# First expert layer's weights split into two fp16 parts in the attention layer in front, not in the routing

## The chip, the cores and the metric

The kernel runs on one core of a Trainium2 chip. The core has a tensor engine (PE, with its weight loads PEld), a vector engine (DVE), a scalar engine (ACT), GpSimd (POOL) and a queue engine for transfers (SP). Each engine takes its own instructions in the order in which they were written, and semaphores hold an instruction back until another engine has reached a count. The metric is the device time of one execution in microseconds (us).

## The reference, cut to what matters

A block of eight layers works on `x` of 32 x 128 tokens x 128 channels (float32), with a residual connection around each. The first two are meant here:

```
x = x + L0_xattn(ctx, ctx, layernorm(x))        # one-head attention, 120 keys for each batch row
x = x + L0_ffn(layernorm(x))                    # 8 experts, every token goes through all of them

L0_ffn(x):
    router = softmax(x @ w_router); gate = softmax(x @ w_gating / 0.1)
    cw = router * gate; cw = cw / (sum(cw) + 1e-9)
    h_e = silu(x @ w_gate[e]) * (x @ w_up[e])   # w_gate, w_up: 8 x 128 x 512
    out = sum_e cw[e] * (h_e @ w_down[e])       # w_down: 8 x 512 x 128
```

## The kernel before, in words

The layers follow one another as stages, each a block of instruction lists, one list an engine, with a barrier of all engines at its end. Two stages matter.

`one_head("L0")` is the attention. It goes over the 32 batch rows in eight turns of four, as a software pipeline: step `s` runs from 0 to 10, and in one step turn `s` is normalised, transposed and projected, turn `s-1` gets its scores and its softmax, turn `s-2` is multiplied with the values and projected out, and turn `s-3` is added to `X`. In the code below the engines' lists for one step are written out one after the other. ACT takes in step `s`: `PT` of turn s-2 (L356), `xnT` of turn s (L362), the four Exp of turn s-1 (L370), `OT` (L378), `kT` (L387), `qT` (L389). DVE takes: the addition to `X` of turn s-3 (L424), the row maximum of turn s-1 (L435), its negation (L437), the normalisation of turn s+1 (L401), the statistics of turn s-3 (L444), reciprocal and product of the softmax (L450, L452), `V` of turn s (L459), and two passes over the mask of the next attention layer (L551, L553). SP loads the context of turn `t` and, behind it, the three weight matrices of expert `t` (`load_expert`), so that the eight experts arrive during the eight turns.

`experts("E0")` is the expert layer. Its first half, the routing, goes over eight turns of 512 tokens: DVE normalises (L702), PE transposes (L775), ACT copies to `xs` (L673), PE multiplies with the router (L780), DVE fetches the logits (L716). ACT and DVE also split the tokens into a high and a low fp16 part (L675, L712). In the same turns the weights of one expert are split: ACT writes the high part, 256 * w rounded to fp16, of a 128 x 1536 block (L664), and DVE the low part, 256 * w minus the high part (L707). The second half multiplies with all experts.

The split is done in place. In `arena` the loaded expert `e` lies one block further up than its split form, so the split of expert `e` overwrites the loaded weights of expert `e-1`. Therefore the high part of expert `e` waits until the low part of expert `e-1` is written (semaphore `w_low`, L663), and each low part waits for its own high part (`w_high`, L706).

Of the kernel before, what the change touches and what calls it, by code (L numbers as in the profile page):

```python
# [78 lines left out]
class Core:  # L79


    def __init__(self, nc, ctx, ins, outs):
        self.nc, self.ins, self.outs = nc, ins, outs

        def sb(name, shape, dt=F32):
            return ctx.enter_context(nc.sbuf_tensor(name, shape, dt))

        self.X = sb("X", [S, B, D])
        self.stat = sb("stat", [S, B, 2])
        self.stats6 = sb("stats6", [S, B, 6])  # L90
        self.norm_work = sb("norm_work", [S, 2, B])
        self.rstd = sb("rstd", [S, B])
        self.small = sb("small", [128, SMALL_WIDTH])
        self.arena = sb("arena", [128, 3 * F0 * (E + 1)])
        self.ident16 = sb("ident16", [128, 128], BF16)
        self.ones_row = sb("ones_row", [1, S])
        self.wide = sb("wide", [128, 12288])
        self.psum = ctx.enter_context(nc.psum_tensor("banks", [128, 8 * 512], F32))
        self.bank = [self.psum[:, i * 512:(i + 1) * 512] for i in range(8)]
        self.raw_by_key = sb("raw_by_key", [KEYS, B], I32)  # L100
        self.by_key_in = ctx.enter_context(nc.semaphore("by_key_in"))
        self.fold, self.selector = sb("fold", [128, 32]), sb("selector", [128, 8, 128], BF16)
        self.ones16 = sb("ones16", [128, 128], BF16)
        self.blank = self.wide[:, 11520:11520 + ROW]
        self.blank_made = ctx.enter_context(nc.semaphore("blank_made"))
        self.blanked = ctx.enter_context(nc.semaphore("blanked"))
        self.by_expert = nc.dram_tensor("by_expert", (E * B * S + TILE, ROW), F32).ap()
        self.results = nc.dram_tensor("results", (2 * B * S, D), F32).ap()
        self.rest_in = ctx.enter_context(nc.semaphore("rest_in"))
        self.apart = ctx.enter_context(nc.semaphore("apart"))  # L110
        self.arena_in = ctx.enter_context(nc.semaphore("arena_in"))
        self.wide_in = ctx.enter_context(nc.semaphore("wide_in"))
        self.w1_in = sb("w1_in", [128, 36, 32])
        self.w1_sem = ctx.enter_context(nc.semaphore("w1_in_sem"))
        self.arena2_in = ctx.enter_context(nc.semaphore("arena2_in"))
        self.inner = self.wide[:, 0:B * D].rearrange("p (b d) -> p b d", b=B)
        self.w3_in = sb("w3_in", [128, 3, F0])
        self.w3_sem = ctx.enter_context(nc.semaphore("w3_in_sem"))
        self.masks_made = ctx.enter_context(nc.semaphore("masks_made"))
        self.masks_logged = ctx.enter_context(nc.semaphore("masks_logged"))  # L120
        self.seq_mask, self.seq_shut = self.wide[0:B, 11776:11776 + KEYS], self.wide[0:B, 12032:12032 + KEYS]
        self.seq_in = ctx.enter_context(nc.semaphore("seq_in"))
        self.seq_log = nc.dram_tensor("seq_log", (B, KEYS), F32).ap()
# [102 lines left out]
class Turn:  # L226
# [6 lines left out]
    def runs(self, k):  # L233
        return self.own if k >= 0 else self.before
# [50 lines left out]
def one_head(c, n, masked, scale):  # L285
# [8 lines left out]
    with ExitStack() as ctx:  # L294
# [50 lines left out]
        def _(act):  # L345
# [4 lines left out]
            for s in range(TURNS + 2):  # L350
# [29 lines left out]
                if runs(t):  # L380
                    act.wait_ge(k_done, t + 1)
                    if t:
                        act.wait_ge(s_done, t)
                    if masked:
                        nc.scalar.activation(kT[:, :], K_BANK[:, 0:WK], ACT.Identity, bias=c.w("L1_bk")).then_inc(kT_made, 1)
                    else:
                        nc.scalar.activation(kT[:, :], K_BANK[:, 0:WK], ACT.Copy).then_inc(kT_made, 1)  # L387
                        act.wait_ge(q_done, t + 1)
                        nc.scalar.activation(qT[:, :], Q_BANK[:, :], ACT.Identity, bias=c.w("L0_bq")).then_inc(q_made, 1)  # L389

        @block.vector
        def _(dve):
# [26 lines left out]
            for s in range(TURNS + 3):  # L419
# [41 lines left out]
                t = s - 3  # L461
                if runs(t) and not masked:
                    mask_for_layer1(c, dve, t)
            if not masked:
                seq_mask_for_layer1(c, dve)

# [79 lines left out]
def mask_for_layer1(c, dve, turn):  # L546

    v, part = c.nc.vector, slice(turn * (QUAD * KEYS), (turn + 1) * (QUAD * KEYS))
    shut, cell = c.wide[:, 0:3840], c.wide[:, 3840:7680]
    dve.wait_ge(c.wide_in, 32)  # L550
    v.tensor_scalar(shut[:, part], cell[:, part], 0.0, MINUS_INFINITY, ALU.is_le, ALU.mult).then_inc(c.masks_made, 1)  # L551
    dve.wait_ge(c.masks_made, turn * 2 + 1)
    v.tensor_scalar(cell[:, part], cell[:, part], LEAST, None, ALU.max).then_inc(c.masks_made, 1)  # L553
# [48 lines left out]
X_UP, W_UP, H_UP = 16.0, 256.0, 4.0  # L602


def experts(c, n, second):


# [8 lines left out]
    with ExitStack() as ctx:  # L616
# [5 lines left out]
        def sem(name):  # L622
            return take(f"{n}_{name}")
# [15 lines left out]
        xs_made = Tally(sem("xs_made"), 1)  # L639
        x_high = Tally(sem("x_high"), 1)  # L640
        x_low = Tally(sem("x_low"), 1, 2)
        w_high = Tally(sem("w_high"), 1)
        w_low = Tally(sem("w_low"), 1, 1)
        routed = Tally(sem("routed"), 1, 2)
        logits_made = Tally(sem("logits_made"), 1, 2)
        powers, weighed = sem("powers"), sem("weighed")
# [3 lines left out]
        with nc.Block() as block:  # L650
# [5 lines left out]
            @block.scalar  # L656
            def _(act):
                rstd_on_scalar(c, act, shifted, rooted)
                act.wait_ge(c.arena2_in if second else c.arena_in, 16 * (1 + E if second else 3 * E))
                with act.Fori(0, TURNS // 2) as i:  # L660
                    for k in range(2):
                        turn = i * 2 + k
                        wait_apart(act, w_low.sem, w_low.at(turn, -1), c.apart)  # L663
                        nc.scalar.activation(W_flat[:, bass.ds(turn * (2 * cols), cols)], loaded[:, bass.ds(turn * cols, cols)],  # L664
                                             ACT.Copy, scale=W_UP).then_inc(w_high.sem, 1)
                        act.wait_ge(turned.sem, turned.at(turn, 0))
                        act.wait_ge(routed.sem, routed.at(turn, -2))
                        act.wait_ge(x_low.sem, x_low.at(turn, -2))
# [22 lines left out]
            @block.vector  # L691
            def _(dve):
                rstd_on_vector(c, dve, shifted, rooted)
                for t in (x_low, w_low, logits_made):
                    dve.sem_inc(t.sem, t.credit)

                def run(s, parity, first, second_half):
# [5 lines left out]
                                                    c.rstd[:, bass.ds(at, 1)], ALU.subtract, ALU.mult).then_inc(normed.sem, 1)  # L703
                    if second_half:
                        turn, k = s - 1, 1 - parity
                        dve.wait_ge(w_high.sem, w_high.at(turn, 0))  # L706
                        nc.vector.scalar_tensor_tensor(out=W_flat[:, bass.ds(turn * (2 * cols) + cols, cols)],  # L707
                                                       in0=loaded[:, bass.ds(turn * cols, cols)], scalar=W_UP,
                                                       in1=W_flat[:, bass.ds(turn * (2 * cols), cols)],
                                                       op0=ALU.mult, op1=ALU.subtract).then_inc(w_low.sem, 1)  # L710
                        dve.wait_ge(x_high.sem, x_high.at(turn, 0))
                        nc.vector.scalar_tensor_tensor(out=XT[:, 1, bass.ds(turn * TOK, TOK)], in0=xs[:, k, :], scalar=X_UP,  # L712
                                                       in1=XT[:, 0, bass.ds(turn * TOK, TOK)],
# [1845 lines left out]
```

## Time and profile before

| | us |
|---|---|
| timed runs | 1966.37, 1970.20, 1970.53 |
| median of them | 1970.20 |
| the profiled execution | 1966.78 |
| its span in the trace | 1965.0 |
| `one_head("L0")`: first DVE row to last DVE row | 11.86 to 78.2 |
| routing of `experts("E0")`: first DVE row to the last logits | 79.13 to 112.9 |

The span runs from the first to the last instruction; 1.8 us of the profiled execution lie outside it. The two stages above take some 100 us of it, and the second half of the expert layer begins at 120.45.

### The profile page before, as it was taken

What the parts mean: (1) busy time and instruction counts of PE and PEld (TensorE: products, weight loads), DVE (VectorE), ACT (ScalarE), POOL (GpSimd) and SP (SyncE); (2) the same over time, 40 slices, a digit from 0 to 9 for tenths busy, and PEclk for the clock granted to TensorE, in tenths of its full rate; (3) what the DMA queues carried; (4) which work ended last, traced back from release to release, by engine and by line L of the source; (5) the groups of instructions that cost most, each with busy time, mean ns of one, the idle gap of its engine ahead of it and who ended that gap; (6) DMA issues with size and microseconds to landing.
All of it is one profiled execution on the core that took longest, in us unless ns stands there. A gap on an engine that the chain in (4) does not pass through costs nothing. (4 is left out here: it accounts for less than half of the span.)

```text
span 1965.0 us, 47525 instructions
## 1 busy us (share of the span) xinstructions
PE 1564.3 (80%) x17091; PEld 1013.5 (52%) x17098; DVE 1476.6 (75%) x3615; ACT 1191.9 (61%) x2318; POOL 148.8 (8%) x164
## 2 busy tenths in 40 slices
PE   6779999999999755078999899973199569999465
PEld 4546666666665532035666466653088436665233
DVE  6778777787787668877777689966299676666678
ACT  4565555555555538847777587752089556665376
POOL 0000000000000000000000000006656400000000
PEclk9879999999999868589999899985599889999755
DMA  7249600000000200000012000001122310000000
GB/s 281 50 99 200 95 0 0 0 0 0 0 0 0 76 6 1 0 7 17 13 30 71 1 3 3 2 2 44 60 65 78 106 44 12 7 12 2 1 12 32
DMA packets 74972, 70.26 MB, mean 36 GB/s; under 512 B 8672, under 2 KB 65890, under 8 KB 74411
## 3 DMA queue, kind: packets, MB, share of 16 engines
q1 hardware_dynamic: 70063, 57.47, 12.0%
q0 software_dynamic: 4544, 8.47, 1.3%
q8 instruction: 113, 1.85, 0.4%
q10 hardware_dynamic: 192, 1.98, 0.2%
q14 instruction: 60, 0.49, 0.1%
HBM read 40.16 MB, written 28.66 MB: 35 GB/s over the span
## 5 line engine op out<-in xcount | busy, mean ns | idle before, releaser
L917 PE MATMUL banks<-E_XT,arena 128*128 (+1 forms) x1536 | 374.5, 380 | 7.8 <-ACTq L837 7.8
L847 ACT ACTIVATE E_H<-E_h 128x512 f16<-128x512 f32 x256 | 161.3, 630 | 225.0 <-DVE E_h L875 225.0
L875 DVE SCALAR_TENSOR_TENSOR E_h<-banks,E_act_out 128x512 f32<-128x512 f32 x256 | 176.3, 689 | 108.5 <-ACT E_act_out L856 104.4
L937 PEld LDWEIGHTS banks<-arena,E_H 128*128 128x128 f16 x3072 | 186.7, 98 | 76.2 <-DVE E_H L881 30.8
L937 PE MATMUL banks<-arena,E_H 128*128 128x128 f16 x3072 | 213.4, 219 | 8.3 <-DVE E_H L881 8.3
L917 PEld LDWEIGHTS banks<-E_XT,arena 128*128 128x128 f16 x1536 | 140.0, 98 | 130.3 <-ACTq L837 7.9
L1978 DVE TENSOR_REDUCE X_neg_max<-banks 128x8 f32<-128x960 f32 x128 | 148.0, 1157 | 45.9 <-PE banks L2159 45.6
L881 DVE SCALAR_TENSOR_TENSOR E_H<-E_h,E_H 128x512 f16<-128x512 f32 x256 | 174.4, 681 | 0.0
L856 ACT ACTIVATE E_act_out<-banks 128x512 f32<-128x512 f32 x256 | 148.4, 580 | 0.0
L1885 ACT ACTIVATE X_PT<-banks 120x1024 f32<-120x1024 f32 x64 | 65.6, 1025 | 56.1 <-PE banks L2178 56.0
L1631 PE MATMUL banks<-wide,G_WT_down 128*128 128x512 f32 x48 | 23.6, 633 | 80.2 <-DVE wide L1586 80.2
L1071 POOL DMA_INDIRECT results<-wide,E_xt x78 | 80.7, 1035 | 60.7 <-ACT wide L1133 40.6
L2197 PE MATMUL banks<-X_PT,X_V 120*32 120x128 f32 x2048 | 82.5, 279 | 2.3 <-ACT X_negT L1874 1.3
L1882 ACT ACTIVATE X_PT<-banks,X_shut_by_key 120x1024 f32<-120x1024 f32 x64 | 71.4, 1115 | 17.7 <-PE banks L2178 15.6
L1978 DVE TENSOR_REDUCE F_neg_max<-banks 128x8 f32<-128x1024 f32 x64 | 77.9, 1217 | 1.0 <-PE banks L2159 0.9
L2086 PE MATMUL banks<-X_halves,small 128*128 128x480 f16 (+1 forms) x256 | 71.8, 379 | 3.7 <-DVE X_halves L1941 3.6
L899 DVE SCALAR_TENSOR_TENSOR X<-banks,E_tmp,X 128x128 f32 (+1 forms) x256 | 71.7, 342 | 1.1 <-PE banks L937 1.1
L1885 ACT ACTIVATE F_PT<-banks 128x1024 f32<-128x1024 f32 x64 | 65.9, 1030 | 7.8 <-PE banks L2178 7.6
L2113 PE MATMUL banks<-small,X_OT 128*128 128x128 f32 x256 | 53.9, 292 | 17.5 <-ACT X_OT L1890 16.8
L2217 PE MATMUL banks<-ident 128*128 128x512 bf16 x108 | 35.6, 432 | 36.4 <-PEq L144 36.4
L1117 ACT ACTIVATE E_g<-banks,small 128x256 f32<-128x256 f32 x156 | 61.8, 500 | 0.0
L1329 PE MATMUL banks<-E_H,arena 128*128 128x256 f16 x468 | 58.8, 274 | 2.5 <-DVE E_H L1249 0.9
(412 smaller groups left out, 3566.0 us busy)
## 6 DMA issues: line engine op xcount, KB each, us to landing
by_expert<-wide SPq DMA_DIRECT2D x1, 16770.0 KB, 95.5
E_xt<-by_expert SPq DMA_DIRECT2D x39, 130.0 KB, 2.2
wide<-results SPq DMA_DIRECT2D x8, 512.0 KB, 4.8
L_ctxT<-in_ctxT SPq DMA_DIRECT2D x16, 240.0 KB, 3.1
X_ctxT<-in_ctxT SPq DMA_DIRECT2D x16, 240.0 KB, 2.6
X<-in_x SPq DMA_DIRECT2D x4, 512.0 KB, 4.8
arena<-in_L_ffn_w_gate SPq DMA_DIRECT2D x8, 256.0 KB, 3.6
arena<-in_L_ffn_w_up SPq DMA_DIRECT2D x8, 256.0 KB, 4.0
```

The lines of the kernel that those rows point to most:

```text
L847: nc.scalar.activation(H[:, u % 2, 0, :], h[:, u % 2, :], ACT.Copy, scale=H_UP).then_inc(h_high.sem, 1)
L856: nc.scalar.activation(act_out[:, t % 2, :], c.bank[t % 2][:, :], ACT.Silu, scale=1 / (X_UP * W_UP)).then_inc(acted.sem, 1)
L875: nc.vector.scalar_tensor_tensor(out=h[:, t % 2, :], in0=c.bank[2 + t % 2][:, :], scalar=1 / (X_UP * W_UP), in1=act_out[:, t % 2, :], op0= ...
L881: nc.vector.scalar_tensor_tensor(out=H[:, u % 2, 1, :], in0=h[:, u % 2, :], scalar=H_UP, in1=H[:, u % 2, 0, :], op0=ALU.mult, op1=ALU.subtract
L899: last = nc.vector.scalar_tensor_tensor(out=Xb, in0=c.bank[6 + e % 2][:, b * D:(b + 1) * D], scalar=factor[:, bass.ds(first + b, 1), e % E ...
L917: last = nc.tensor.matmul(bank[:, :], W[:, e, w_part, at:at + 128], XT[:, x_part, bass.ds(turn.i * TOK, TOK)], start=(k == 0), stop=(k == 2))
L937: last = nc.tensor.matmul(c.bank[6 + e % 2][:, b * D:(b + 1) * D], H[:, u % 2, h_part, b * S:(b + 1) * S], W[:, e % E, w_part, D_COLS + f ...
L1071: nc.gpsimd.indirect_dma_start(c.results, bass.IndirectOffsetOnAxis(xt[:, t % XBUF, k, D:D + 1].bitcast(I32), 0), y[:, t % 2, k, :], None, ...
L1885: nc.scalar.activation(PT[:, u % 2, :], ST_BANKS[0:NK, :], ACT.Exp).then_inc(exped.sem, 1)
L1978: nc.vector.tensor_reduce(neg_max[:, :], by_head.rearrange("q i (g k) -> q i g k", g=GROUPS), AX.X, ALU.max, negate=True).then_inc(maxed.s ...
L2086: last = nc.tensor.matmul(dst[:, 0:width], spread[:, 2 * k + half, g, :], halves[:, k, half, 0:width], start=(half == 0), stop=(half == 1))
L2197: last = nc.tensor.matmul(OT_BANK[32 * g:32 * g + 32, i * S:(i + 1) * S], V[:, slot.place(u), b, GROUPS * slot.rows(u, i)[0] + g, :], PT[: ...
```

## The change

`experts` loses both instructions of the weight split with their waits, and ACT's wait for all weight loads at its start. `one_head` gains them for the layer L0: ACT writes the high part of expert `s-2` as its last instruction of step `s` (`expert_high`), DVE the low part of expert `s-3` as its last instruction of step `s` (`expert_low`). The instructions keep their size, 128 x 1536. The wait of each high part for the low part of the expert before it stays.

```
+def expert_high(c, act, e):
+    cols, loaded, _ = split_layout(c, False)
+    W = c.arena[:, 0:E * cols].bitcast(F16)
+    act.wait_ge(c.arena_in, 16 * 3 * (e + 1))
+    if e:
+        act.wait_ge(c.w_low, e)
+    c.nc.scalar.activation(W[:, e * 2 * cols:e * 2 * cols + cols], loaded[:, e * cols:(e + 1) * cols], ACT.Copy, scale=W_UP
+                           ).then_inc(c.w_high, 1)
+
+def expert_low(c, dve, e):
+    cols, loaded, _ = split_layout(c, False)
+    W = c.arena[:, 0:E * cols].bitcast(F16)
+    dve.wait_ge(c.w_high, e + 1)
+    c.nc.vector.scalar_tensor_tensor(out=W[:, e * 2 * cols + cols:(e + 1) * 2 * cols], in0=loaded[:, e * cols:(e + 1) * cols],
+                                     scalar=W_UP, in1=W[:, e * 2 * cols:e * 2 * cols + cols], op0=ALU.mult, op1=ALU.subtract
+                                     ).then_inc(c.w_low, 1)
...
 one_head, ACT, end of step s:
                         nc.scalar.activation(qT[:, :], Q_BANK[:, :], ACT.Identity, bias=c.w("L0_bq")).then_inc(q_made, 1)
+                if runs(s - 2) and not masked:
+                    expert_high(c, act, s - 2)
...
 one_head, DVE, end of step s:
                     mask_for_layer1(c, dve, t)
+                    expert_low(c, dve, t)
...
 experts, ACT:
-                act.wait_ge(c.arena2_in if second else c.arena_in, 16 * (1 + E if second else 3 * E))
...
-                        wait_apart(act, w_low.sem, w_low.at(turn, -1), c.apart)
-                        nc.scalar.activation(W_flat[:, bass.ds(turn * (2 * cols), cols)], loaded[:, bass.ds(turn * cols, cols)],
-                                             ACT.Copy, scale=W_UP).then_inc(w_high.sem, 1)
...
 experts, DVE:
-                        dve.wait_ge(w_high.sem, w_high.at(turn, 0))
-                        nc.vector.scalar_tensor_tensor(out=W_flat[:, bass.ds(turn * (2 * cols) + cols, cols)],
-                                                       in0=loaded[:, bass.ds(turn * cols, cols)], scalar=W_UP,
-                                                       in1=W_flat[:, bass.ds(turn * (2 * cols), cols)],
-                                                       op0=ALU.mult, op1=ALU.subtract).then_inc(w_low.sem, 1)
```

Where this puts the instructions: first ACT in one step of `one_head`, before the change.

```order
L356 ACTIVATE L_PT<-banks 120x512 [waits L0_pv_done,L0_p_turned]
L362 ACTIVATE L_xnT<-banks 128x512 [waits L0_q_done,L0_turned]
L370 ACTIVATE L_P,L_sums<-banks,L_neg_max 128x120 [waits L0_pn_made,L0_maxed]
L370 ACTIVATE L_P,L_sums<-banks,L_neg_max 128x120 x3
L378 ACTIVATE L_OT<-banks 128x512 [waits L0_o_done,L0_pv_done]
L387 ACTIVATE L_kT<-banks 128x480 [waits L0_s_done,L0_k_done]
L389 ACTIVATE L_qT<-banks,small 128x512 [waits L0_q_done]
L356 ACTIVATE L_PT<-banks 120x512 [waits L0_pv_done,L0_p_turned]
```

And the end of a step and the start of the next on ACT with the change (line numbers are those of the changed kernel, three or more higher).

```order
L388 ACTIVATE L_kT<-banks 128x480 [waits L0_s_done,L0_k_done]
L390 ACTIVATE L_qT<-banks,small 128x512 [waits L0_q_done]
L616 ACTIVATE arena<-arena 128x1536 [waits w_low,arena_in]
L357 ACTIVATE L_PT<-banks 120x512 [waits L0_pv_done,L0_p_turned]
L363 ACTIVATE L_xnT<-banks 128x512 [waits L0_q_done,L0_turned]
```

Between `qT` of one step and `PT` of the next now stands the high part, with a wait for `w_low`.

DVE in `one_head`, the end of a step and the start of the next, before:

```order
L459 TENSOR_TENSOR L_V<-banks,small 120x512 [waits L0_pv_done,L0_v_done]
L551 TENSOR_SCALAR wide<-wide 128x480 [waits wide_in]
L553 TENSOR_SCALAR wide<-wide 128x480 [waits masks_made]
L424 TENSOR_TENSOR X<-X,banks 128x512 [waits L0_o_done]
L435 TENSOR_REDUCE L_greatest<-banks 128x4 [waits L0_exped,L0_s_done]
```

The same place with the change:

```order
L462 TENSOR_TENSOR L_V<-banks,small 120x512 [waits L0_pv_done,L0_v_done]
L555 TENSOR_SCALAR wide<-wide 128x480 [waits wide_in]
L557 TENSOR_SCALAR wide<-wide 128x480 [waits masks_made]
L625 SCALAR_TENSOR_TENSOR arena<-arena 128x1536 [waits w_high]
L427 TENSOR_TENSOR X<-X,banks 128x512 [waits L0_o_done]
L438 TENSOR_REDUCE L_greatest<-banks 128x4 [waits L0_exped,L0_s_done]
```

The low part, whose end is what `w_low` counts, stands behind both mask passes and in front of the next addition to `X`.

## Rows read from the trace of the kernel before

**Rows 1.** Busy us of PE, PEld, DVE, ACT, POOL; PEclk; DMA share; GB/s.

```profile
44.00:50.00 6.00, 6.00 (x43) 4.71 (x42) 4.82 (x15) 3.60 (x13) 0.00 (x0) 1.00 0.60 175
662.00:669.00 7.00, 5.68 (x39) 4.16 (x37) 5.41 (x18) 4.10 (x13) 0.00 (x0) 1.00 0.23 71
79.00:113.00 34.00, 22.89 (x96) 19.45 (x96) 30.40 (x66) 23.70 (x27) 0.00 (x0) 0.50 0.20 41
```

**Rows 2.** Timeline of DVE, one step: start us, duration us, line, [idle before and releaser].

```profile
46.14 0.69 DVE L424 TENSOR_TENSOR X<-X,banks 128x512 f32<-128x512 f32 x1 [0.48 <-PE banks L538]
47.46 0.66 DVE L435 TENSOR_REDUCE L_greatest<-banks 128x4 f32<-128x480 f32 x1 [0.64 <-PE banks L486]
...
50.04 0.16 DVE L450 RECIPROCAL L_rcp<-L_sums 128x4 f32<-128x4 f32 x1
...
50.81 0.68 DVE L459 TENSOR_TENSOR L_V<-banks,small 120x512 f32<-120x512 f32 x1
51.41 0.40 DVE L551 TENSOR_SCALAR wide<-wide 128x480 f32<-128x480 f32 x1
51.85 0.41 DVE L553 TENSOR_SCALAR wide<-wide 128x480 f32<-128x480 f32 x1
52.74 0.69 DVE L424 TENSOR_TENSOR X<-X,banks 128x512 f32<-128x512 f32 x1 [0.48 <-PE banks L538]
```

**Rows 3.** Timeline of ACT in the same step of one_head.

```profile
46.58 0.60 ACT L356 ACTIVATE L_PT<-banks 120x512 f32<-120x512 f32 x1 [1.15 <-PE banks L476]
47.90 0.60 ACT L362 ACTIVATE L_xnT<-banks 128x512 f32<-128x512 f32 x1 [0.73 <-PE banks L495]
48.39 0.36 ACT L370 ACTIVATE L_P<-banks,L_neg_max 128x120 f32<-128x120 f32 x1
...
49.65 0.22 ACT L370 ACTIVATION_READ_ACCUMULATOR L_P<-banks,L_neg_max 128x1 f32 x1
```

**Rows 4.** Timeline of PE in the same step of one_head.

```profile
47.70 1.06 PE L507 MATMUL banks<-L_PT,L_V 120*128 120x128 f32 x8
48.59 0.97 PE L515 MATMUL banks<-L_ctxT,small 128*128 128x480 f32 x2
49.40 1.03 PE L520 MATMUL banks<-small,L_ctxT 128*120 128x128 f32 x8
```

**Rows 5.** Timeline, routing of the later expert layer: its split, DVE then ACT.

```profile
1331.57 1.22 DVE L1188 SCALAR_TENSOR_TENSOR arena<-arena 128x1024 f16<-128x1024 f32 x1
...
1332.83 1.06 ACT L1095 ACTIVATE arena<-arena 128x1024 f16<-128x1024 f32 x1 [6.37 <-DVE arena L1188]
```

**Rows 6.** Timeline, last steps of one_head before the barrier.

```profile
65.94 0.69 DVE L424 TENSOR_TENSOR X<-X,banks 128x512 f32<-128x512 f32 x1 [0.61 <-PE banks L538]
...
71.38 0.69 DVE L424 TENSOR_TENSOR X<-X,banks 128x512 f32<-128x512 f32 x1
71.81 0.60 ACT L356 ACTIVATE L_PT<-banks 120x512 f32<-120x512 f32 x1 [1.68 <-PE banks L476]
...
75.50 0.69 DVE L424 TENSOR_TENSOR X<-X,banks 128x512 f32<-128x512 f32 x1 [1.78 <-PE banks L538]
```

**Rows 7.** Timeline, one turn of the routing, and the last logits.

```profile
85.62 1.09 PE L775 MATMUL banks<-small,E_xn 128*128 128x128 f32 x4
85.67 1.48 ACT L664 ACTIVATE arena<-arena  x1 [1.00 <-DVE arena L707]
...
87.06 0.58 ACT L673 ACTIVATE E_xs<-banks 128x512 f32<-128x512 f32 x1
87.43 1.76 DVE L707 SCALAR_TENSOR_TENSOR arena<-arena  x1
87.69 1.89 PE L780 MATMUL banks<-small,E_xs 128*128 128x16 f32 x8 [0.97 <-ACT E_xs L673]
...
89.42 1.09 PE L775 MATMUL banks<-small,E_xn 128*128 128x128 f32 x4
...
112.70 0.23 DVE L716 COPY E_logits<-banks 128x64 f32<-128x64 f32 x1
```

More of the change, by code:

```diff
@@ L108, in __init__ @@
         self.results = nc.dram_tensor("results", (2 * B * S, D), F32).ap()
+        self.w_high, self.w_low = ctx.enter_context(nc.semaphore("w_high")), ctx.enter_context(nc.semaphore("w_low"))
         self.rest_in = ctx.enter_context(nc.semaphore("rest_in"))
@@ L641, in experts @@
         x_low = Tally(sem("x_low"), 1, 2)
-        w_high = Tally(sem("w_high"), 1)
-        w_low = Tally(sem("w_low"), 1, 1)
         routed = Tally(sem("routed"), 1, 2)
@@ L693, in _ @@
                 rstd_on_vector(c, dve, shifted, rooted)
-                for t in (x_low, w_low, logits_made):
+                for t in (x_low, logits_made):
                     dve.sem_inc(t.sem, t.credit)
```

## The prediction, made before the changed kernel ran

> **What bounds the kernel now.** I read the stretches with their granted clock first, then the timeline engine by engine through one step of the attention, through its last steps, and through the turns of the routing. The page's shares of busy time are means over all stages and say nothing on a change in two of them.
>
> In the attention PE is the bound. In the stretch from 44 to 50 it is busy for 6.00 of 6.00 us at a granted clock of 1.00, while DVE has 4.82 and ACT 3.60 [rows 1]. The step repeats every 52.74 - 46.14 = 6.60 us, and DVE stands idle twice in it, each time for PE: 0.48 in front of the addition to X and 0.64 in front of the row maximum [rows 2]. ACT waits for PE too, 1.15 and 0.73 in front of its first two instructions [rows 3].
>
> In the routing PE isn't full: 22.89 of 34 us, at a granted clock of 0.50, the lower of its two levels (1.2 GHz) [rows 1]. There the weight split sets part of the pace: the high part waits 1.00 for the low part before it, and since the high part stands in front of xs on ACT, xs starts at 87.06, although PE's transposes were through at 85.62 + 1.09 = 86.71 [rows 7].
>
> **Part 1, the routing loses the split.** What is left is PE's own chain with ACT in the middle: transposes 1.09, 0.04 to xs (such a handover is in rows 5: 1331.57 + 1.22 = 1332.79 to 1332.83), xs 0.58, then 0.05 to the router product (87.06 + 0.58 = 87.64 to 87.69), and 1.73 from there to the next transposes (87.69 to 89.42) [rows 5, 7]. That is 3.49 us a turn at the lower clock. The second of the eight transposes starts at 85.62 as before, as no split delayed the first turn. The last turn's logits then come 6 x 3.49 + (1.09 + 0.04 + 0.58 + 0.05 + 1.89 + 0.04) = 24.63 later, at 110.25 instead of 112.70 [rows 7]: **-2.45 us**. The 8 x (1.48 + 1.76) = 25.9 us of split work thus leave the stage with a tenth of their length gained, because PE's chain lies just beneath. DVE's work of a turn without the split is at most (30.40 - 8 x 1.76) / 8 = 2.0 us [rows 1, 7] and stays beneath 3.49. What follows the logits (softmax, table loads, barrier) moves up as a whole.
>
> **Part 2, the attention gains the split.** On DVE a low part holds the queue for 1.76 - 0.08 = 1.68 us (an instruction begins 0.08 before the one in front ends: 50.81 + 0.68 against 51.41) [rows 2, 7]. The first low part starts when the mask passes are issued, 51.85 + 0.33 = 52.18 in the step shown, and the addition behind it would start at 52.74 [rows 2]: 0.56 is idle, **+1.12** is not.
>
> From the second on there is more than DVE's sum. The high part of an expert stands on ACT in front of PT of the next step, and it waits for the low part of the expert before, which is DVE's last instruction of the same step. So ACT can't start the next step until DVE has ended this one, and DVE's next step then waits for what ACT and PE make from there. In-order queueing is what makes this bite, and rows 5 show it: there ACT stood idle for 6.37 us in front of such a high part.
>
> The Trainium skill says the same in "TensorE: Matmul & The Clock Gate", section "Architectural detail: the array is 16x 32x32, not 1x 128x128": the queues of ScalarE and VectorE are strictly first in, first out. It speaks against this place for the split. If ACT's PT could pass the waiting high part, the sum would be the first rival's below instead of the forecast's; the trace agrees with the rule by its 6.37 us.
>
> The loop, step by step: low part's end to high part 0.04 [rows 5]; high part to PT 1.48 - 0.11 = 1.37 (the overlap on ACT: 47.90 + 0.60 against 48.39) [rows 3, 7]; PT 0.60 + 0.04; the product with V to the next product 0.89, that to the V projection 0.81, the V projection 1.03 + 0.04 [rows 4]; then DVE: V to mask 0.60, mask to mask 0.44, to the low part 0.33, low part 1.76 [rows 2, 7]. The sum is 7.95. The other way round, through xnT 0.49, Exp 0.49 + 1.48 + 0.04, reciprocal to V 0.77 [rows 2, 3], gives 0.04 + 1.37 + 0.49 + 0.49 + 1.48 + 0.04 + 0.77 + 0.60 + 0.44 + 0.33 + 1.76 = 7.81, a little less. So the step is 7.95 instead of 6.60 and the bound goes from PE to this loop. Low parts 0 to 4 are four such steps apart: 4 x 1.35 = **+5.40**.
>
> The last steps: between the low parts of experts 4 and 5 there is no new turn, hence no V and no xnT: 0.04 + 1.37 + 0.49 + 1.48 + 0.04 + 0.77 + 0.44 + 0.33 + 1.76 = 6.72 against 71.38 - 65.94 = 5.44 [rows 6]: **+1.28**. Then the low part of expert 5 ends 0.08 behind the start of the addition, and high part, PT and what PE and ACT do up to the last addition follow: 0.08 + 0.04 + 1.37 + (75.50 - 71.81 = 3.69) = 5.18 against 75.50 - 71.38 = 4.12 [rows 6]: **+1.06**. The last low part stands in front of the barrier with nothing beside it: **+1.68**. The attention thus grows by 1.12 + 5.40 + 1.28 + 1.06 + 1.68 = **10.54 us**.
>
> Edits at nothing: the first high part, which waits for no low part, falls into ACT's gap of 1.15 in front of PT, and what it needs above that is covered, as PT ends at 47.18 and the product with V starts at 47.70 [rows 3, 4]; the waits for the weight loads (each expert is loaded two steps before its high part); SP's loads, which follow PE's V projection, come up to 1.35 later a step and still lie steps ahead of their use. PE's clock stays: an attention stage further on runs with PE busy for 5.68 of 7 us at 1.00 [rows 1], and 6.60 of 7.95 is no less.
>
> **Sum.** 10.54 - 2.45 = **+8.1 us**. Against the profiled execution: 1966.78 + 8.1 = 1974.9. The timed runs before fall into two pairs with it, about 1966.5 and 1970.4, and the median is of the upper pair: 1970.2 + 8.1 = 1978.3. I take the middle, **1976.5**.
>
> Bounds: the attention's growth is at least what DVE's queue alone gives: its busy issue time of a step is 6.60 - 0.56 - (47.46 - 46.14 - 0.61 = 0.71) = 5.33, with the low part 7.01, so 4 x 0.41 + 1.12 + 1.68 = 4.4 us and nothing for the last steps: net +2.0. At most each handover from DVE to ACT takes as long as one between ACT and DVE in the routing, 87.43 - (85.67 + 1.48) = 0.28 instead of 0.04 [rows 7]: 7 x 0.24 = 1.7 more, net +9.8. I take 0.04 because rows 5 are the same two instructions written out without a loop, as the change writes them.
>
> **The rivals.**
> *ACT's wait costs nothing* (the low part is always done in time): only DVE's sum counts, net +2.0, 1968.8 to 1972.2, within 0.2%. The position of the low part at DVE's step end speaks against it. Chance 0.06.
>
> *PE's clock rises in the routing* (the other side). With the split gone PE has shorter gaps, and if the granted clock goes to its upper level (2.4 GHz) at the second turn, PE's parts halve: 0.55 + 0.04 + 0.58 + 0.05 + 0.87 = 2.09 a turn and 2.21 at the end, 85.62 + 6 x 2.09 + 2.21 = 100.4 instead of 112.7: -12.3, net -1.8, 1965.0 to 1968.4, not slower. Each turn at the upper level is worth 1.40, so it cancels the loss once six of the seven have it. Against it: through 34 us with PE busy for two thirds the clock stayed at 0.50 [rows 1], and PE's busy share only goes from (1.09 + 1.89) / 3.8 to the same over 3.49. The Trainium skill ("TensorE: Matmul & The Clock Gate", Part 1) has sustained matmul activity lift the clock, which would give this rival's time; the 0.50 in rows 1 doesn't bear it out for this mix. Chance 0.06.
>
> *PE's clock falls in the attention*, since PE now waits over a microsecond in each step: PE's 6.60 would double and the time grow by tens of us. The 1.00 at 5.68 of 7 [rows 1] speaks against it. Chance 0.03.
>
> **How the numbers follow.** The forecast has 0.83, of which 0.04 falls under the bound of 0.2% (3.9 us, about what a measurement of this kernel can tell from no change). 0.02 is left for what I don't see, on the faster side. Slower: 0.79 + 0.03 = 0.82. Same: 0.04 + 0.06 + 0.05 of the clock's rise = 0.15. Faster: 0.01 + 0.02 = 0.03. The range: the forecast with both bounds and both pairs of runs goes from 1966.4 + 2.0 to 1970.5 + 9.8; I set 1970 to 1982, which leaves out most of the clock's two cases and the lowest of the first rival, about 0.15.
>
> **What would show it.** In the changed profile the additions to X in steps 4 to 7 stand 7.9 to 8.0 apart, ACT's high part starts 0.04 behind the end of a low part, its idle time is put down to DVE, and PE's V-product waits for PT. The last DVE instruction of the attention comes near 88.7 instead of 78.2, and from there to the last logits it is 2.4 us shorter than before, at a clock of 0.50. A step of 7.0 would say that ACT's wait is free; a routing turn near 2.1 that the clock rose; a turn still near 3.8 that the split wasn't what held xs.

## The result, and the profile after

| | before | after |
|---|---|---|
| median of 4 runs, us | 1969.75 (1966.37 to 1970.53) | 1984.27 (1981.74 to 1985.92) |
| the profiled execution, its span, us | 1966.78, 1965.0 | 1984.94, 1983.1 |

The changed kernel is slower by 14.5 us, a ratio of 1.0076 with a 95% interval of 1.0058 to 1.0093. The forecast was slower, by 8.1 us; 1984.3 lies above the range of 1970 to 1982.

The stretches first (columns as in [rows 1]). PE is the bound no more in a step of the attention: 6.87 of 8.12 us. The clock holds there, but falls at 77, in the attention's last steps; before it was still 1.00 when the attention ended at 78. In the routing DVE's and ACT's busy times have shrunk (30.40 to 18.54 and 23.70 to 12.60), PE's 22.88 is that of [rows 1], still at 0.50.

```profile
57.48:65.60 8.12, 6.87 (x47) 5.21 (x46) 7.06 (x19) 5.47 (x14) 0.00 (x0) 1.00 0.17 54
76.00:77.00 1.00, 1.00 (x9) 0.88 (x9) 0.00 (x0) 1.00 (x7) 0.00 (x0) 1.00 0.00 0
77.00:78.00 1.00, 0.82 (x3) 0.32 (x3) 0.71 (x2) 0.71 (x3) 0.00 (x0) 0.52 0.00 0
92.00:126.00 34.00, 22.88 (x96) 19.45 (x96) 18.54 (x58) 12.60 (x19) 0.00 (x0) 0.50 0.21 41
```

One step on DVE and ACT, with two rows of PE, in order of time (start us, duration us, line; the counterpart of [rows 2, 3]). The additions to X stand 57.48 - 49.37 = 8.11 apart, where [rows 2] have 6.60. DVE's gap in front of the addition is gone; instead it waits for ACT's sums (0.79) and for PE's V (0.17).

```profile
47.70 1.75 DVE L625 SCALAR_TENSOR_TENSOR arena<-arena 128x1536 f16<-128x1536 f32 x1
48.40 0.60 PE L480 MATMUL banks<-small,L_Pn 128*120 128x128 f32 x4
...
49.37 0.68 DVE L427 TENSOR_TENSOR X<-X,banks 128x512 f32<-128x512 f32 x1
49.54 1.49 ACT L616 ACTIVATE arena<-arena 128x1536 f16<-128x1536 f32 x1 [1.67 <-DMA arena<-in_L_ffn_w_gate]
...
50.94 0.58 ACT L357 ACTIVATE L_PT<-banks 120x512 f32<-120x512 f32 x1
...
51.57 1.16 PE L511 MATMUL banks<-L_PT,L_V 120*128 120x128 f32 x8 [1.25 <-ACT L_PT L357]
...
53.41 0.18 DVE L453 RECIPROCAL L_rcp<-L_sums 128x4 f32<-128x4 f32 x1 [0.79 <-ACT L_P L371]
...
54.45 0.69 DVE L462 TENSOR_TENSOR L_V<-banks,small 120x512 f32<-120x512 f32 x1 [0.17 <-PE banks L524]
...
55.81 1.75 DVE L625 SCALAR_TENSOR_TENSOR arena<-arena 128x1536 f16<-128x1536 f32 x1
57.48 0.68 DVE L427 TENSOR_TENSOR X<-X,banks 128x512 f32<-128x512 f32 x1
```

The low part ends at 47.70 + 1.75 = 49.45 and ACT's high part starts at 49.54, then PT, then PE's product with V after an idle time of 1.25: the loop of the prediction. PT itself could have started earlier: PE's transposes of P, which it copies, were through at 48.40 + 0.60 = 49.00, and ACT was idle until 49.54; but PT came at 50.94, behind the high part that waited in front of it in ACT's queue. The releaser named at 49.54 is a weight load, and that is misleading: the start follows the low part's end by 0.09, as it does in every step of the loop; two steps on, at 65.77, the low part is named with the same idle time (1.66); and the same instruction in e1 below doesn't wait for any load.

The last steps, the counterpart of [rows 6]. The last two additions are 87.55 - 80.48 = 7.07 apart, before 4.12. PE's products there take 2.07, where such a group takes 1.16 at the clock of 1.00 (first row).

```profile
75.91 1.16 PE L511 MATMUL banks<-L_PT,L_V 120*128 120x128 f32 x8 [1.68 <-ACT L_PT L357]
...
77.77 2.07 PE L542 MATMUL banks<-small,L_OT 128*128 128x128 f32 x8 [0.18 <-ACT L_OT L379]
...
80.48 0.68 DVE L427 TENSOR_TENSOR X<-X,banks 128x512 f32<-128x512 f32 x1
...
82.68 2.07 PE L511 MATMUL banks<-L_PT,L_V 120*128 120x128 f32 x8 [1.99 <-ACT L_PT L357]
...
85.44 2.07 PE L542 MATMUL banks<-small,L_OT 128*128 128x128 f32 x8 [0.15 <-ACT L_OT L379]
87.55 0.69 DVE L427 TENSOR_TENSOR X<-X,banks 128x512 f32<-128x512 f32 x1 [3.06 <-PE banks L542]
```

A turn of the routing, the counterpart of [rows 7], the last logits, and the first expert products. The transposes repeat every 103.04 - 99.39 = 3.65, where 3.49 was forecast. From their end, 99.39 + 1.09 = 100.48, to xs on ACT it takes 0.18, where 0.04 was forecast.

```profile
99.39 1.09 PE L789 MATMUL banks<-small,E_xn 128*128 128x128 f32 x4
...
100.66 0.60 ACT L692 ACTIVATE E_xs<-banks 128x512 f32<-128x512 f32 x1 [2.22 <-PE banks L789]
101.31 1.89 PE L794 MATMUL banks<-small,E_xs 128*128 128x16 f32 x8 [0.82 <-ACT E_xs L692]
...
103.04 1.09 PE L789 MATMUL banks<-small,E_xn 128*128 128x128 f32 x4
...
125.12 0.22 DVE L730 COPY E_logits<-banks 128x64 f32<-128x64 f32 x1 [0.43 <-PE banks L794]
...
132.90 6.78 PE L931 MATMUL banks<-E_XT,arena 128*128 128x512 f16 x18 [7.82 <-ACTq L851]
```

Where the time came from, at the landmarks of the two profiled executions:

| | before | after | later by | of it new |
|---|---|---|---|---|
| first addition to X (no low part yet) | 32.94 | 33.56 | 0.62 | 0.62, not the change's |
| second (first low part) | 39.54 | 41.26 | 1.72 | +1.10 |
| sixth (four steps) | 65.94 | 73.71 | 7.77 | +6.05 |
| seventh | 71.38 | 80.48 | 9.10 | +1.33 |
| last | 75.50 | 87.55 | 12.05 | +2.95 |
| last DVE pass of the stage | 78.01 | 91.72 | 13.71 | +1.66 |
| last logits | 112.70 | 125.12 | 12.42 | -1.29 |
| first expert product | 120.49 | 132.90 | 12.41 | 0 |

The 0.62 are there before any split: PE's transposes in front of that addition start at 28.08 instead of 27.46, and the first high part only at 32.74.

Behind these landmarks the 18 first expert products take 6.78 instead of 5.55: the clock is up from 124 on before, 3.5 behind their start, and only after 138 in the changed kernel, 5 or more behind it. The first transposes of the next attention (`one_head("L1")`) start 13.1 later, and its last addition to X comes 14.5 later, 717.94 instead of 703.44: there too the clock falls in the last steps, and earlier than before. The last two gaps between its additions are 7.17 and 6.38, before 6.26 and 6.32. The spans of the two profiled executions differ by 18.1, more than the medians, as the one before is among the fastest of its kernel; what the rest behind these 14.5 us is stays open.

```profile
704.39 0.69 DVE L427 TENSOR_TENSOR X<-X,banks 128x512 f32<-128x512 f32 x1 [0.83 <-PE banks L542]
...
711.56 0.69 DVE L427 TENSOR_TENSOR X<-X,banks 128x512 f32<-128x512 f32 x1 [1.74 <-PE banks L542]
...
717.94 0.69 DVE L427 TENSOR_TENSOR X<-X,banks 128x512 f32<-128x512 f32 x1 [4.79 <-PE banks L542]
```

### The profile page after: what moved, and what is told of

Same layout as the page of the kernel before. It is cut to its first block and busy times, and to the rows that moved or that the text cites. A ratio compares the mean times of both kernels' runs of the same rounds, so it can differ in the third digit from the quotient of the medians.

```text
span 1983.1 us, 47502 instructions
## 1 busy us (share of the span) xinstructions
PE 1580.6 (80%) x17098; PEld 1022.4 (52%) x17098; DVE 1477.5 (75%) x3615; ACT 1191.3 (60%) x2318; POOL 148.6 (7%) x164
```

## The experiments

All of them start from the changed kernel but the last, which starts from the one before. e1 to e4 ran on one chip beside the kernel before (1971.0 us), e5 to e7 on another (1972.1), e8 to e10 on a third (1970.7). "Matmuls with no use" are bf16 products of an identity into a PSUM bank that nothing reads (`keep_warm`); no experiment leaves work out.

Rows between the ones shown are left out where a fence has rows of several engines or an ellipsis.

**e1: the low part out of the loop.** It moves from the end of DVE's step to its middle, in front of the next addition's statistics.

```
                     norm(s + 1)
                 t = s - 3
+                if runs(t) and not masked:
+                    expert_low(c, dve, t)
...
                     mask_for_layer1(c, dve, t)
-                    expert_low(c, dve, t)
```

> The changed kernel with one move: DVE writes the low part of an expert in the middle of its step, behind the normalisation and in front of the statistics, instead of as its last instruction. ACT's high part stays at its step's end with the same wait. Theory (ACT and DVE wait for each other across the step's border): the low part is done before ACT comes to the next high part, so a step is DVE's own sum, 7.0 us instead of 8.11, the last DVE instruction of the attention comes 3 to 4 us later than in the kernel before instead of 13.1 (start shift aside), and the whole is some 8 us faster than the changed kernel, 1971 to 1977. Rival (the step is longer because of the added work itself, wherever it stands): step still near 8.1, no difference to the changed kernel.

Measured: 1972.87 us, ratio 1.0008 (0.9997 to 1.0019): it is 1.9 us above the kernel before, where the changed kernel is 14.5 above. The additions are 56.10 - 49.14 = 6.96 apart, and the high part follows qT on ACT without a wait. The last steps keep the clock of 1.00. First the timeline of DVE and ACT:

```profile
51.52 1.75 DVE L626 SCALAR_TENSOR_TENSOR arena<-arena 128x1536 f16<-128x1536 f32 x1
...
53.36 0.69 ACT L390 ACTIVATE L_qT<-banks,small 128x512 f32<-128x512 f32 x1 [0.31 <-PE banks L531]
53.95 1.48 ACT L617 ACTIVATE arena<-arena 128x1536 f16<-128x1536 f32 x1
```

The stretch of its last steps, with the columns of [rows 1]:

```profile
72.00:80.00 8.00, 4.44 (x29) 3.41 (x29) 7.90 (x19) 4.88 (x8) 0.00 (x0) 1.00 0.00 0
```

The same instructions in the same stage thus cost 0.36 a step instead of 1.51. It was mostly the place of the low part behind everything else on DVE that cost, by ACT's wait for it; the work itself, with DVE now busy for 6.86 of a step's 6.96 us, costs the 0.36.

**e2: which wait the instruction itself carries.** A wait that a program states before an instruction either rides on it or stands on one ahead of it in the queue. Before the change, the wait of xs for `turned` rode on it; after it doesn't. In the lists of ACT's queue (the semaphore of `turned` is listed under an earlier holder of its number, `x_in3`), before, after, and in e2:

```
84 L673 ACTIVATE E_xs<-banks 128x512 [waits L0_normed,L0_k_done,x_in3]

85 L686 REGISTER_ALU [waits x_in3]
86 L692 ACTIVATE E_xs<-banks 128x512 [waits L0_normed,L0_turned]

85 L687 REGISTER_ALU [waits L0_turned,L0_normed]
86 L692 ACTIVATE E_xs<-banks 128x512 [waits x_in3]
```

The turn's register arithmetic, which the split's own instructions had needed and done earlier, now stands behind the wait that ends last. e2 states that wait last, so that it rides on xs. In the high part it is the other way round: of its two waits the one stated first rides, and in the changed kernel that is the wait for the weight loads; so e2 states the one for `w_low` first.

```
+                        act.wait_ge(x_low.sem, x_low.at(turn, -2))
+                        act.wait_ge(routed.sem, routed.at(turn, -2))
                         act.wait_ge(turned.sem, turned.at(turn, 0))
-                        act.wait_ge(routed.sem, routed.at(turn, -2))
-                        act.wait_ge(x_low.sem, x_low.at(turn, -2))
```

> The changed kernel with the waits of two ACT instructions written in another order, so that the wait that ends last is carried by the instruction itself: xs of the routing (wait for PE's transposes) and the high part in the attention (wait for the low part). Theory (in the changed kernel that wait sits on a register or semaphore instruction in front, and what is queued between them costs the time): transposes to xs 0.04 instead of 0.18, routing turn 3.51 instead of 3.65; low part to high part 0.04 instead of 0.09, step 8.06 instead of 8.11. Rival (an engine that has stood idle takes longer to start, whatever carries the wait): both unchanged. In all about 1.4 us less than the changed kernel, which the times alone will hardly tell.

Measured: 1977.54 us, ratio 1.0039 (1.0026 to 1.0051). The turn is 101.45 - 97.94 = 3.51, xs starts 0.04 behind the transposes, and the step is 8.05.

```profile
97.94 1.09 PE L789 MATMUL banks<-small,E_xn 128*128 128x128 f32 x4
99.07 0.60 ACT L692 ACTIVATE E_xs<-banks 128x512 f32<-128x512 f32 x1 [2.08 <-PE banks L789]
...
101.45 1.09 PE L789 MATMUL banks<-small,E_xn 128*128 128x128 f32 x4
```

So the forecast's 3.49 was right, to 0.02, for a wait that rides on its instruction. From the attention's end to the last logits this kernel is 2.4 us shorter than before, the forecast's 2.45. At the last logits it is 122.7 against 125.1 in the changed kernel: 1.1 from the turns, 0.2 from four steps, and 1.0 from the last addition, for the reason that follows. That is 2.4 of the 6.7 us between the medians. Another 3.2 lie in the next attention's last steps, where the instructions are the same: in this profile the clock stayed up there, and the last two gaps are 6.26 and 4.13. So the median of e2 is no measure of its edit; the turn and the step are.

**e3 and e6: the clock in the last steps.** Matmuls with no use on PE in the last two steps, 4 in each (e3), then 4 and 12 (e6):

```
                     done.then_inc(p_turned, 1)
+                    if s >= TURNS and not masked:
+                        keep_warm(c, X_T, 4 if s == TURNS else 12)
```

> The changed kernel with four matmuls of 512 columns, whose result nobody reads, on PE behind the transposes of P in the last two steps of the attention, where PE waits for ACT. Theory (in the last steps PE's granted clock fell to the lower level because PE had too little to do, and that is what made the last addition 1.9 us later than the sum had it): the clock stays at 1.00 up to the last product, the last two additions to X stand 5.2 apart instead of 7.07. Rival (the last steps are long by ACT's and DVE's chain alone): still about 7, or longer by the added matmuls.

Measured: 1980.09 us, ratio 1.0048 (1.0031 to 1.0065). The clock held longer and fell at 83, within the last products: the last additions are 86.99 - 80.49 = 6.50 apart. That left it undecided what the fall costs, hence e6.

> The changed kernel with matmuls of 512 columns, whose result nobody reads, on PE behind the transposes of P in the last two steps of the attention: four in the last but one as before, twelve instead of four in the last. Theory (the fall of PE's granted clock made the last steps longer): the clock stays at 1.00 to the last product, the last addition comes 5.2 to 5.4 after the one before it instead of 7.07. Rival (chain alone): 6.5 or more even at a clock of 1.00.

Measured: 1979.34 us, ratio 1.0044 (1.0031 to 1.0057). The clock stays at 1.00 to the end of the stage, and the last additions are 85.61 - 80.37 = 5.24 apart. The prediction's sum for this place was 5.18. The stretches, then DVE's timeline:

```profile
80.00:84.00 4.00, 3.28 (x18) 1.70 (x16) 3.93 (x9) 2.20 (x3) 0.00 (x0) 1.00 0.00 0
84.00:88.00 4.00, 1.21 (x9) 0.97 (x8) 2.70 (x9) 1.85 (x2) 0.00 (x0) 1.00 0.00 0
```

```profile
80.37 0.68 DVE L427 TENSOR_TENSOR X<-X,banks 128x512 f32<-128x512 f32 x1
...
85.61 0.69 DVE L427 TENSOR_TENSOR X<-X,banks 128x512 f32<-128x512 f32 x1 [1.23 <-PE banks L544]
```

In this gap the fall is worth 7.07 - 5.24 = 1.8 us; from the sixth addition to the last it is 13.84 - 12.28 = 1.6, since the added matmuls lengthen the gap before (7.04 instead of 6.77). The profiles of the four kernels with this stage and no such matmuls (after, e2, e4, e7) all have the fall at about 77 (0.50 to 0.62 from 77 to 78, and in e2 0.96 already from 76 to 77); in e2 and e7 the clock was up again from 81 to 83, and there the last gap is 6.10 and 6.16, between the two.

**e4 and e7: the clock in the routing.** Two matmuls with no use behind each turn's transposes (e4), then four (e7).

```
                         last.then_inc(turned.sem, 1)
+                        keep_warm(c, c.bank[7], 4)
                         pe.wait_ge(xs_made.sem, xs_made.at(turn, 0))
```

> The changed kernel with two matmuls of 512 columns, whose result nobody reads, in each turn of the routing, on PE between the transposes and the router product, where PE waits for ACT. Rival of the prediction (the clock rises in the routing): if PE's granted clock rises with this, a turn comes to 2.1 to 2.4 us and the routing to some 9 us less; that would show that the forecast's 0.50 was a matter of PE's load and not of the stage. If it stays at 0.50, a turn stays at 3.65 to 3.75 and the whole is the same as the changed kernel.

Measured: 1983.77 us, ratio 1.0068 (1.0051 to 1.0084), within the scatter of the changed kernel. PE is busier by 6.6 us, and the clock of the whole stretch is still 0.50:

```profile
92.00:126.00 34.00, 29.51 (x112) 21.64 (x112) 18.53 (x58) 12.61 (x19) 0.00 (x0) 0.50 0.22 41
```

> The changed kernel with four matmuls of 512 columns, whose result nobody reads, in each turn of the routing instead of two, so that PE has no gap left there. If the granted clock rises from 0.50 to 1.00 the turn falls from 3.65 to about 2.5 in spite of the added work, and the whole by up to 8 us against the changed kernel; this would keep the rival of the rising clock alive for denser turns. If it stays at 0.50, a turn grows to about 4.5 and the whole by 6 to 7 us.

Measured: 1972.6 us, ratio 1.0013 (0.9995 to 1.0031). With four, PE has no gap left in the stretch, the clock rises at the end of the first turn, between 97 and 98, and the turn is 103.14 - 100.76 = 2.38, although PE spends 102.22 - 101.23 = 0.99 of it on products of no use. The stretches, then PE's timeline:

```profile
96.00:100.00 4.00, 4.00 (x22) 2.49 (x20) 2.36 (x8) 1.83 (x4) 0.00 (x0) 0.79 1.14 186
100.00:114.00 14.00, 14.00 (x96) 9.87 (x96) 10.44 (x33) 7.32 (x12) 0.00 (x0) 1.00 0.00 0
```

```profile
100.76 0.63 PE L789 MATMUL banks<-small,E_xn 128*128 128x128 f32 x4
101.23 1.03 PE L2232 MATMUL banks<-ident 128*128 128x512 bf16 x4
102.22 1.06 PE L795 MATMUL banks<-small,E_xs 128*128 128x16 f32 x8
103.14 0.64 PE L789 MATMUL banks<-small,E_xn 128*128 128x128 f32 x4
```

The rival of the rising clock thus describes this routing well (its sum is 2.09 a turn without the added matmuls, measured are 2.38 with them) and fails only in that the clock doesn't rise by itself.

**e10: is the move needed for that?** The same four matmuls in the kernel before.

> The kernel before with the 4 matmuls with no use in each routing turn, and nothing else. If DVE's row of the turn (its low part 1.76, then 0.69, 0.22 and 1.1: 3.77 of a turn of 3.85 us) sets the turn while the split is in it, PE's clock gives nothing there: the turn stays at 3.8 to 3.9 and the time within 0.2% of the kernel before. Then the move is what opens the room that e7 and e8 use. If PE's clock alone was the limit of the turns before too, the turn falls well under 3.8 and the time by several us, and the move is not needed for the gain of e7.

Measured: 1972.67 us, ratio 1.0014 (0.9999 to 1.0028). Here the clock rises too, to 1.00 from about 90 on, and the turn stays 101.17 - 97.36 = 3.81, with PE waiting 1.40 in each for ACT's xs:

```profile
96.19 1.76 DVE L707 SCALAR_TENSOR_TENSOR arena<-arena  x1 [0.29 <-ACT arena L664]
97.36 0.64 PE L775 MATMUL banks<-small,E_xn 128*128 128x128 f32 x4
98.23 1.48 ACT L664 ACTIVATE arena<-arena  x1 [1.01 <-DVE arena L707]
99.62 0.58 ACT L673 ACTIVATE E_xs<-banks 128x512 f32<-128x512 f32 x1
100.00 1.76 DVE L707 SCALAR_TENSOR_TENSOR arena<-arena  x1 [0.29 <-ACT arena L664]
100.26 1.07 PE L781 MATMUL banks<-small,E_xs 128*128 128x16 f32 x8 [1.40 <-ACT E_xs L673]
101.17 0.63 PE L775 MATMUL banks<-small,E_xn 128*128 128x128 f32 x4
```

DVE's low parts are 100.00 - 96.19 = 3.81 apart, and the high part waits for each. The split in the turns is thus a loop of its own: low part 1.76, 0.28 to the high part, high part 1.48, 0.29 to the next low part, 3.81 in all. The kernel before has the same loop at the low clock: its high parts start at 85.67 and 89.48, again 3.81 apart. With the split in the turns as they are written, a faster PE doesn't shorten the turn. The move takes this limit away and uncovers PE's chain at the low clock, 0.16 to 0.3 us shorter; what it opens beyond that needs the clock.

**e5, e8, e9: better placed versions of the change.** e5 has the high part one step earlier, the low part in the middle of DVE's step, the waits of e2, and the mask passes moved into the routing's turns.

```
-                if runs(s - 2) and not masked:
-                    expert_high(c, act, s - 2)
+                if runs(s - 1) and not masked:
+                    expert_high(c, act, s - 1)
...
                     norm(s + 1)
+                if runs(s - 2) and not masked:
+                    expert_low(c, dve, s - 2)
...
-                    mask_for_layer1(c, dve, t)
-                    expert_low(c, dve, t)
```

> A version built on what the first runs showed: the split stays in the attention, but one step earlier (high part of expert s-1 at ACT's step end, low part of expert s-2 in the middle of DVE's step), the waits that end last are carried by their own instructions, and DVE's two mask passes for the next attention layer go from the attention's steps to the routing's turns, where DVE has become idle. Theory: DVE's sum of a step is 7.01 - 0.77 = 6.24, below PE's 6.60, so the step is 6.60 again; the low part of the last expert falls into DVE's idle time before the last addition, and the attention ends about 1 us earlier than in the kernel before; the routing turn is 3.51. Together 3 to 4 us less than the kernel before, ratio 0.998 to 0.999. Rival (two engines' added work lengthens the attention in any case): step at 7 or more, no gain over the kernel before.

Measured: 1969.65 us, ratio 0.9984 (0.9967 to 1.0001), which doesn't tell it from the kernel before. The steps are 6.73 long, where 6.60 was expected, the turns 3.51; in the trace the last logits come 1.6 us ahead of before.

e8 is e5 with the mask passes left in the attention, and e7's four matmuls; e9 has in addition

```
                         last.then_inc(routed.sem, 1)
+                keep_warm(c, c.bank[7], 28)
                 if second:
```

> Two remedies at once, to see whether they add up: the split stays in the attention but its low part stands in the middle of DVE's step and its high part one step earlier, with the waits in the order of e2, and PE gets 4 matmuls with no use in each routing turn, as in e7. If the two losses are separate (the steps' ping-pong between ACT and DVE; PE's gaps that keep its clock at 0.50 in the routing), the gains of e1 (1984.3 - 1972.9 = 11.4 us) and of e7 (1984.3 - 1972.6 = 11.7 us) add: 1984.3 - 23.1 = 1961 us, a ratio of about 0.994, with additions to X some 6.9 apart and turns of 2.37. If the one remedy eats the other (the clock does not rise in the routing, or DVE's steps stay at 8), the time is about 1970 to 1973 and the turn 3.5 or the step 8.

> As e8, and 28 more matmuls with no use behind the routing's last logits, in the 7.8 us in which PE waits for the first expert layer's gate weights of the tokens. If the first expert products are long only because PE's clock has fallen in that wait (18 products of 512 columns in 5.53 to 6.57 us in the runs so far, against 6 in 1.46, so 18 in 4.4, later), they take about 4.4 us here and the time is 1 to 2 us below e8's. If the first products are long for another reason (their weights, or data that comes late), nothing changes: within 0.5 us of e8.

Measured: e8 1963.5 us, ratio 0.9978 (0.9956 to 0.9999); e9 1964.64 us, ratio 0.9973 (0.9962 to 0.9984), against 1970.7 before. Both intervals lie below 1, e8's only just, and both medians below those of either kernel. The steps are 6.97, the turns 2.24. The gains of e1 and e7 add only in part: 1961 us and a ratio of 0.994 were expected, and both intervals lie above 0.994. Where the rest went stays open. In e9 the first expert products take 4.04 instead of 6.66, and of these 2.6 us 1.2 come back as a wait for the first hidden values:

```profile
104.44 6.20 PE L2234 MATMUL banks<-ident 128*128 128x512 bf16 x28
112.72 4.04 PE L934 MATMUL banks<-E_XT,arena 128*128 128x512 f16 x18 [2.08 <-ACTq L854]
117.99 0.84 PE L954 MATMUL banks<-arena,E_H 128*128 128x128 f16 x12 [1.23 <-DVE E_H L898]
```

What is left, 1.4 us, is as expected in the trace and too small for the times: e8 and e9 can't be told apart by them. In e8's profile the clock fell in the attention's last step, in e9's, with the same instructions there, it didn't; the last gap is 5.85 and 3.80. When exactly the clock falls there isn't settled by the program alone.

## Why the prediction was wrong

The sign and the mechanism were right, the size was not: 14.5 instead of 8.1. By the prediction's own steps:

- *First low part, +1.12*: +1.10. Right.
- *The step of 7.95, +5.40*: 8.11, +6.05. The loop is the one forecast: e1 breaks it at the one edge from low part to high part, and the step falls to 6.96, the 7.01 of DVE's queue alone. The size: the high part starts 0.09 behind the low part's end instead of 0.04, as [rows 5] had it, since the instruction has a second wait here, for the weight loads, and that one rides on it instead of the wait for `w_low` (e2: 0.04, step 8.05); and the product with V lasts 0.99 to the next product after PE's wait, where [rows 4] have 0.89 for a PE that came from other work. The row was taken from a PE that doesn't wait, for a place where the forecast itself made it wait.
- *The seventh addition, +1.28*: +1.33. Right.
- *The last addition, +1.06*: +2.95. **This term failed.** The sum of 5.18 holds at a clock of 1.00 (e6: 5.24), but the clock had fallen. The step "PE's clock stays" compared the busy share of a full step, 6.60 of 7.95, with a stretch further on; the last steps have less PE work and longer waits (1.68 and 1.99 in front of the product with V), and they weren't looked at by themselves. The rival of the falling clock was weighed for the whole stage only. The trace of the kernel before held a sign: the 1.00 from 662 to 669 in [rows 1] is the middle of the next attention, and in that attention's last steps the clock fell, at 697 (first row below). What sets the fall off stays open. A wait of 1.68 alone doesn't: the kernel before has one of that length in its own last steps, ending at 70.18, with PE busy for 2.10 of 4.00 us, and its clock stayed at 1.00 (the other rows, all before).

```profile
697.00:698.00 1.00, 0.89 (x5) 0.48 (x3) 0.85 (x2) 0.08 (x1) 0.00 (x0) 0.50 0.07 16
68.00:72.00 4.00, 2.10 (x15) 1.45 (x13) 3.09 (x10) 2.15 (x10) 0.00 (x0) 1.00 0.01 2
70.18 1.16 PE L538 MATMUL banks<-small,L_OT 128*128 128x128 f32 x8 [1.68 <-ACT L_OT L378]
```

- *The last low part, +1.68*: +1.66. Right.
- *The routing's turn of 3.49, -2.45*: 3.65, -1.29. **This term failed too.** The handover of 0.04 came from a row in which the wait rides on the instruction. The diff takes away an instruction in front of xs that had needed register arithmetic, and in the queue this arithmetic now carries the wait that ends last; e2 puts that wait back on xs and has 3.51 and -2.4. The prediction took the order of ACT's queue into account for the attention and not for the routing, where the list above shows this.

By these terms the two stages give 13.1 - 1.3 = +11.8 us instead of +8.1: 0.65 + 0.05 from the steps, 1.89 from the last addition and 1.16 from the routing. The 2.7 us between 11.8 and the 14.5 of the medians are only in part accounted for. Two places are seen in the traces where the same instructions take longer, the first expert products (+1.2, 0.7 of it left at the next attention) and that attention's last steps (+1.0), both with the clock. The former can stay short with the split moved: they take 5.54 in e6 and 5.53 in e5, as before the change (5.55), and 6.2 to 6.9 in e1 to e4, e7, e8 and the changed kernel. The latter differ between profiles with the same instructions there: the last two gaps together are 12.6 in the kernel before, 13.5 in the changed one and in e1, 10.4 in e2, e5, e7 and e8, by where the clock fell. Such places can make runs of one kernel differ by some us, and which part of the 2.7 the change has caused stays open.

The range took in the bounds of one handover (0.04 to 0.28) and not the clock, which both stages hang on. Of the rivals, *ACT's wait costs nothing* is refuted by the 8.11 and by e1. *The clock rises in the routing* was rightly given little for this kernel, with a price that e7 bears out: from the attention's end to the last logits it is 10.0 us shorter than before with the added work, where the rival had 12.3 without it. *The clock falls in the attention* came true at the end of the stage, at a price of 1.8 us and not of tens. That the sign came out right is no luck, as the loop was forecast to 0.16 us a step; the two terms that failed both made the time longer than forecast, and neither could turn the sign.

## What to carry to other kernels

Work that moves into another engine's idle time can cost more by the place at which its end is waited for than by its length: here, behind the last instruction of a step, it closed a loop through two in-order queues at 1.5 us a step, in the middle of the step it cost 0.36. Read the first and last turns of a loop by themselves, with the clock in mind; here PE, which bounded the middle, stood idle for up to 2 us at a time in the last ones. And after a diff, look in a list of the queue at which wait still rides on its instruction wherever the diff took a neighbour away: the wait that ends last should be the one that rides. The order of the statements doesn't tell: in e2 it was the one stated last for xs, and the one stated first for the high part.

## What was not expected of the hardware

- In the routing the granted clock stayed 0.50 with PE busy for 29.51 of 34 us (e4), and went to 1.00 with PE busy without a gap (e7: 4.00 of 4.00 while it rose, 14.00 of 14.00 behind it). Once up, it stayed up through turns in which PE waited 1.40 of 3.81 (e10).
- Added work made a stage shorter: 4 matmuls with no use in each turn took the turn from 3.65 to 2.38 (e7).
- In the last steps of the attention the clock fell at about 77 in four profiles, behind a wait of 1.68 us that had ended at 75.91 in the changed kernel. In the kernel before it stayed at 1.00 through a wait of the same 1.68, and of e8 and e9, with the same instructions there, it fell in one. In the next attention's last steps the same instructions lost between 0 and 3.2 us by it from one profile to another.
- A late wait that stands on the instructions ahead instead of on the instruction itself cost 0.14 in a turn (0.18 against 0.04) and 0.06 in a step.
